# Cross attention on one core: finer and coarser counts in the loop, and another order of the opening

### Which function is being tuned?

```python
def _L0_xattn_ref(query, key, value, Wq, bq, Wk, bk, Wv, bv, Wo, bo, ln_gamma, ln_beta):
    ...
    q = (query @ Wq + bq).reshape(b, sq, N_HEAD, KEY_DIM)
    k = (key @ Wk + bk).reshape(b, key.shape[1], N_HEAD, KEY_DIM)
    v = (value @ Wv + bv).reshape(b, value.shape[1], N_HEAD, VALUE_DIM)
    scores = jnp.einsum('bqhd,bkhd->bhqk', q, k) / TEMP
    attn = jax.nn.softmax(scores, axis=-1)
    out = jnp.einsum('bhqk,bkhd->bqhd', attn, v).reshape(b, sq, N_HEAD * VALUE_DIM)
    out = out @ Wo + bo + residual
    ...
x = x + _L0_xattn_ref(_layernorm(x, axis=-1), ctx_1024, ctx_1024, ...)
x = x + _L0_attn_ref(_layernorm(x, axis=-1), ...)
x = x + _L0_ffn_ref(_layernorm(x, axis=-1), ...)
```

### What does the change do?

In the loop:
- ScalarE raises its count for the upper halves of q after two pieces (one row half `hp` of the bank) instead of after four, and VectorE waits for each two. The order of the pieces is `hp` outside, `i` inside.
- TensorE waits for the folded heads two at a time, ahead of the scores that read them, instead of for the last four ahead of all scores.
- TensorE raises `scores_done` once a step instead of after each bank, VectorE takes all four peaks in one reduction, and it normalises with one multiply by a broadcast reciprocal instead of four.
- In step 7 VectorE writes the context's lower half ahead of the peaks instead of after them.

In the opening:
- x is loaded first, then the first column halves of Wq and Wk, the biases of q, Wq's second half, context 0, the other contexts, Wk's second half, and the small tensors, Wv and Wo behind. Before, both weights and eight small loads came ahead of x.
- Wk's first eight heads are turned by matmuls with the identity into the banks of the scores, four heads between the two q products and four between the folds; the other eight are turned in steps 0 and 1 of group 0, through the ring. One matmul is issued for each half of the rows, so a head comes out twice, above and below.
- Contexts 1 to 3 are transposed behind the folds, the product for qbk moves to step 0 of group 0.
- The sums of Wq times bk are made on GpSimd by a tree of additions, instead of on VectorE by a reduction.

```diff
-LINKS_PER_GROUP = 47
+LINKS_PER_GROUP = 39
...
     if kind == -1:
-        out += [("ctxT", b) for b in range(GB)]
         out.append(("xT",))
         out += [("q", 1, m) for m in range(2)]
+        out.append(("ctxT", 0))
         out += [("fold", 1, h) for h in range(HALF)]
-        out.append(("qbk",))
+        out += [("ctxT", b) for b in range(1, GB)]
         return out
     for s in range(STEPS):
         half, b = divmod(s, GB)
+        if kind == 0 and s == 0:
+            out.append(("qbk0",))
+        if kind == 0 and s < 2:
+            out += [("wk", 2 * s), ("wk", 2 * s + 1)]
...
+        sp.dma_start(x_in[:, :, :], x_ap(x_tiles, 0)).then_inc(x_loaded, 16)
+        load_w("L0_xattn_Wq", wq_raw, 0, wq_in)
+        load_w("L0_xattn_Wk", wk_raw, 0, wk_in)
+        sp.dma_start(biases[:, 0], t["L0_xattn_bk"].partition_broadcast(P)).then_inc(bk_in, 16)
+        sp.dma_start(bq[:, :], t["L0_xattn_bq"].rearrange("(m p) -> p m", p=P),
+                     allow_slow_non_contiguous=True).then_inc(bq_in, 16)
         sp.dma_start(bq_low[:, :], t["L0_xattn_bq"].rearrange("(h d) -> d h", d=DK),
...
+        load_w("L0_xattn_Wq", wq_raw, 1, wq_in)
...
+        def weights_by_bk(c):
+
+            src = wq_raw[:, c, :] if c < DC else biases[:, 1]
+            nc.gpsimd.tensor_tensor(products[:, 0], src, biases[:, 0], ALU.mult).then_inc(wqb_step, 1)
+            pool.wait_ge(wqb_step, WQB_STEPS * c + 1 + (c == DC))
+            n = DK // 2
+            parts = products[:, 0].rearrange("p (h d) -> p h d", d=DK)
+            for i in range(WQB_STEPS - 1):
+                out = parts[:, :, 0:n] if n > 1 else wqb[:, c, :].unsqueeze(2)
+                nc.gpsimd.tensor_tensor(out, parts[:, :, 0:n], parts[:, :, n:2 * n], ALU.add).then_inc(wqb_step, 1)
...
         def q_upper(g, half, m):
...
-            for i in range(2):
-                for hp in range(2):
+            for hp in range(2):
+                for i in range(2):
                     pair = target * PAIRS + 2 * m + i
                     last = nc.scalar.activation(
                         q_st[0:DK, 4 * m + 2 * i + hp, :], bank[DK * hp:DK * hp + DK, i * GT:(i + 1) * GT],
                         ACT.Identity, bias=bq[DK * hp:DK * hp + DK, pair:pair + 1])
-            last.then_inc(hi_done, 1)
+                last.then_inc(hi_done, 1)
...
         def q_lower(g, half, m):
 
             k, _ = place(g, ("q", half, m))
-            dve.wait_ge(hi_done, nth_hi(g, ("q", half, m)))
             target = 1 - half
-            for i in range(2):
-                for hp in range(2):
+            for hp in range(2):
+                dve.wait_ge(hi_done, nth_hi(g, ("q", half, m, hp)))
+                for i in range(2):
...
         def peaks(g, s):
 
 
-            for j in range(2):
-                dve.wait_ge(scores_done, 2 * (STEPS * g.at + s) + j + 1)
-                last = nc.vector.tensor_reduce(peak[:, s % 2, 2 * j:2 * j + 2],
-                                        scores[:, s % 2, j, :].rearrange("p (i k) -> p i k", i=2), AX_X, ALU.max)
-                if j == 0:
-                    last.then_inc(dve_step, 1)
-                    chain[1] += 1
-            link(last)
+            dve.wait_ge(scores_done, STEPS * g.at + s + 1)
+            link(nc.vector.tensor_reduce(peak[:, s % 2, :],
+                                         scores[:, s % 2, :, :].rearrange("p j (i k) -> p (j i) k", i=2), AX_X, ALU.max))
...
             link(nc.vector.reciprocal(rinv[:, s % 2, :], rsum[:, s % 2, :]))
-            for p in range(PAIRS):
-                last = nc.vector.tensor_scalar(probs[:, s % 2, p, :], probs[:, s % 2, p, :],
-                                               rinv[:, s % 2, p:p + 1], None, ALU.mult)
-            last.then_inc(probs_done, 1)
+            nc.vector.tensor_tensor(probs[:, s % 2], probs[:, s % 2],
+                                    rinv[:, s % 2, :].unsqueeze(2).broadcast_to([P, PAIRS, SK]),
+                                    ALU.mult).then_inc(probs_done, 1)
...
+                if s == STEPS - 1 and g.next:
+                    ctx_lower(g, b)
                 if g.cur:
                     peaks(g, s)
-                if half == 1 and g.next:
+                if g.kind == 0 and s < 2:
+                    for i in range(2 * s, 2 * s + 2):
+                        wk_lower(g, i)
+                if half == 1 and g.next and s < STEPS - 1:
                     ctx_lower(g, b)
...
+        def wk_heads(bank, h):
+
+            for e in range(2):
+                for c in range(DC):
+                    for low in range(2):
+                        last = nc.tensor.matmul(
+                            bank[low * DK:(low + 1) * DK, (e * DC + c) * P:(e * DC + c + 1) * P],
+                            wk_raw[:, c, (h + e) * DK:(h + e + 1) * DK], ident[:, :], start=True, stop=True)
+            return last
...
         def do_scores(g, s):
             half, b = divmod(s, GB)
-            if b == 0:
-
-                for h in range(HALF - RING, HALF):
-                    if half == 0:
-                        wait_freed(pe, g, ("fold", 1, h), -1)
-                    else:
-                        wait_freed(pe, g, ("fold", 0, h))
...
             for p in range(PAIRS):
+                if b == 0:
+
+                    for h in (2 * p, 2 * p + 1):
+                        if half == 0:
+                            wait_freed(pe, g, ("fold", 1, h), -1)
+                        else:
+                            wait_freed(pe, g, ("fold", 0, h))
...
-                if p % 2:
-                    last.then_inc(scores_done, 1)
+            last.then_inc(scores_done, 1)
...
             if g.kind == -1:
-                for b in range(GB):
+                do_xT(g)
+                pe.wait_ge(wq_lo_done, 1)
+                do_q(g, 1, [0])
+                pe.wait_ge(wk_in[0], 16)
+                for j in range(2):
+                    wk_heads(scores[:, j // 2, j % 2, :], 2 * j).then_inc(setup_T, 1)
+                do_q(g, 1, [1])
+                do_ctxT(g, 0)
+                pe.wait_ge(setup_lo, 2)
+                do_fold(g, 1, range(HALF // 2))
+                for j in range(2, 4):
+                    wk_heads(scores[:, j // 2, j % 2, :], 2 * j).then_inc(setup_T, 1)
+                pe.wait_ge(setup_lo, 4)
+                do_fold(g, 1, range(HALF // 2, HALF))
+                for b in range(1, GB):
                     do_ctxT(g, b)
-                do_xT(g)
-                do_q(g, 1)
-                do_fold(g, 1, range(HALF))
-                pe.wait_ge(wqb_done, 1)
-                do_qbk(g)
                 continue
...
+                if g.kind == 0 and s == 0:
+                    pe.wait_ge(wqb_done, 1)
+                    do_qbk(g, ("qbk0",))
+                if g.kind == 0 and s < 2:
+                    for i in range(2 * s, 2 * s + 2):
+                        do_wkT(g, i)
```

More of the change, by code:

```diff
@@ L43 @@
 EARLY = 2
-LINKS_PER_GROUP = 47
+LINKS_PER_GROUP = 39
+WQB_STEPS = 7
 Opening = namedtuple("Opening", "load start step")
@@ L198, in cross_attention @@
     wstage = pc[:, :, :, :].rearrange("p c h n -> p (c h n)")
+    wk_raw = wstage[:, 0:2048].rearrange("p (c n) -> p c n", c=DC)
+    wq_raw = wstage[:, 2048:4096].rearrange("p (c n) -> p c n", c=DC)
     biases = oT[:, :, :].rearrange("p h n -> p (h n)").rearrange("p (i n) -> p i n", i=2)
@@ L202, in cross_attention @@
     scores = scores_banks[:, :, :].rearrange("p (s i) n -> p s i n", s=2)
-    weights_in = sem("weights_in")
+    wq_in = [sem(f"wq_in{i}") for i in range(2)]
+    wk_in = [sem(f"wk_in{i}") for i in range(2)]
     small_in = sem("small_in")
-    biases_in = sem("biases_in")
+    bq_in = sem("bq_in")
+    bk_in = sem("bk_in")
+    bq_wide_in = sem("bq_wide_in")
     wqb_done = sem("wqb_done")
+    wq_hi_done = sem("wq_hi_done")
+    wq_lo_done = sem("wq_lo_done")
     pool_setup = sem("pool_setup")
@@ L238, in cross_attention @@
     ring_turns = Turns(ring_order, -1, GROUPS)
-    SPLIT = ("ctxT", "xT", "fold", "pt")
-    hi_turns = Turns(lambda k: [i for i in ring_order(k) if i[0] in SPLIT or i[0] == "q"], -1, GROUPS)
+    SPLIT = ("ctxT", "xT", "fold", "pt", "wk")
+    hi_turns = Turns(lambda k: [(*i, n) if i[0] == "q" else i for i in ring_order(k)
+                                if i[0] in SPLIT or i[0] == "q" for n in range(2 if i[0] == "q" else 1)],
+                     -1, GROUPS)
     def place(g, key, groups_on=0):
@@ L326, in sync, with load_w @@
[L326 to L331, removed]
+        def load_w(name, raw, half, done):
+            cols = slice(half * HALF * DK, (half + 1) * HALF * DK)
+            sp.dma_start(raw[:, :, cols], t[name][:, cols].rearrange("(c p) n -> p c n", p=P)).then_inc(done[half], 16)
@@ new lines, in sync @@
+        sp.dma_start(x_in[:, :, :], x_ap(x_tiles, 0)).then_inc(x_loaded, 16)
[4 more added lines that the diff above has]
+                     allow_slow_non_contiguous=True).then_inc(bq_in, 16)
```

(186 more changed lines are left out.)

18 lines of the change are left out of this document (removed).

### Where does the old version spend its time?

One profiled execution on the slowest core, in us unless ns is written; L12 is line 12 of the kernel. 1 busy time (PEld: TensorE's weight loads), 2 busy tenths in 40 slices (PEclk: granted clock), 3 DMA queues, 4 the chain that ended last, 5 costly groups with the idle time before them and its releaser, 6 DMA issues. The chain is left out here.

```text
span 2331.5 us, 48890 instructions
## 1 busy us (share of the span) xinstructions
PE 2136.7 (92%) x16724; PEld 1862.6 (80%) x16725; DVE 1592.2 (68%) x3520; ACT 1286.1 (55%) x3078; POOL 689.4 (30%) x653
## 2 busy tenths in 40 slices
PE   4899999999999999999999999779896996999997
PEld 4788888888888888888888888667775885888886
DVE  6668667667667677676676676568885755666665
ACT  4655556556565565565555565356665334555554
POOL 1011011010010010010010110257775174777775
PEclk8999999999999999999999999989998998999999
DMA  4000010010010010010100100262225231333333
GB/s 142 5 24 23 9 31 18 13 31 18 13 31 13 18 31 13 18 31 0 31 22 9 31 9 1 64 220 76 79 79 170 64 100 33 54 54 54 54 54 44
DMA packets 102671, 104.39 MB, mean 45 GB/s; under 512 B 14033, under 2 KB 92625, under 8 KB 102609
## 3 DMA queue, kind: packets, MB, share of 16 engines
q1 hardware_dynamic: 86736, 84.62, 11.6%
q0 software_dynamic: 15872, 18.95, 5.2%
HBM read 72.73 MB, written 30.81 MB: 44 GB/s over the span
## 5 line engine op out<-in xcount | busy, mean ns | idle before, releaser
L484 ACT ACTIVATE probs<-banks,nbias 128x256 f32<-128x256 f32 x512 | 235.6, 474 | 181.1 <-DVE nbias L623 179.3
L816 PE MATMUL banks<-ctxT_hi,qk_hi 128*128 128x256 f32 x1024 | 300.4, 293 | 11.8 <-DVE qk_lo L565 10.6
L816 PE MATMUL banks<-ctxT_hi,qk_lo 128*128 128x256 f32 x1024 | 289.9, 283 | 0.0
L816 PE MATMUL banks<-ctxT_lo,qk_hi 128*128 128x256 f32 x1024 | 288.7, 282 | 0.0
L565 DVE TENSOR_TENSOR pT_lo<-banks,pT_hi 128x512 fp32r<-128x512 f32 x256 | 166.4, 686 | 162.6 <-ACT pT_hi L451 161.6
L451 ACT ACTIVATE qk_hi<-banks 128x512 fp32r<-128x512 f32 x256 | 139.6, 612 | 155.1 <-PE banks L860 152.2
L404 POOL TENSOR_TENSOR rstd<-mv,power 128x2 f32<-128x2 f32 x32 | 22.1, 692 | 674.9 <-DVE mv L665 674.9
L816 PE MATMUL banks<-pT_hi,ctx_hi 128*128 128x512 f32 x512 | 206.9, 404 | 8.6 <-DVE ctxT_lo L565 5.8
L565 DVE TENSOR_TENSOR qk_lo<-banks,qk_hi 128x512 fp32r<-128x512 f32 x256 | 159.2, 683 | 78.5 <-ACT qk_hi L451 78.4
L816 PEld LDWEIGHTS banks<-ctxT_hi,qk_hi 128*128 128x128 f32 x1024 | 193.9, 189 | 15.5 <-issue 13.9
L816 PE MATMUL banks<-pT_hi,ctx_lo 128*128 128x512 f32 x512 | 201.3, 393 | 0.0
(11 more groups left out here) (255 smaller groups left out, 6074.0 us busy)
## 6 DMA issues: line engine op xcount, KB each, us to landing
ctx_raw<-in_ctx_dram SPq DMA_DIRECT2D x64, 256.0 KB, 2.7
experts_w<-in_L_ffn_We_dram SPq DMA_DIRECT2D x24, 512.0 KB, 8.0
x_in<-in_x_dram SPq DMA_DIRECT2D x16, 256.0 KB, 2.8
x_again<-in_x_dram SPq DMA_DIRECT2D x16, 256.0 KB, 2.9
x_stream<-z SPq DMA_DIRECT2D x16, 256.0 KB, 2.2
s_x<-x_stream SPq DMA_DIRECT2D x32, 128.0 KB, 2.1
s_x_again<-x_stream SPq DMA_DIRECT2D x32, 128.0 KB, 2.1
x_normalised<-s_xl SPq DMA_DIRECT2D x32, 128.0 KB, 1.7
```

The costliest lines, as they stand in the source:

```text
L484: nc.scalar.activation(probs[:, s % 2, p, :], scores[:, s % 2, p // 2, (p % 2) * SK:(p % 2 + 1) * SK], ACT.Exp, bias=nbias[:, s % 2, p:p + ...
L816: last = nc.tensor.matmul(out, a, b, start=(n == 0), stop=(n == 3 * len(pairs) - 1))
```

### How fast was the old version?

| | |
|---|---|
| median of 3 runs | 2333.84 us (2331.68 to 2334.49) |
| the profiled execution | 2333.49 us, its span 2331.5 us |
| TensorE (PE) busy | 2136.7 us, 92% |
| VectorE (DVE) busy | 1592.2 us, 68% |
| ScalarE (ACT) busy | 1286.1 us, 55% |
| GpSimd (POOL) busy | 689.4 us, 30% |
| granted TensorE clock, mean | 0.979 |

### Did it help?

Faster: a run takes 1.6% less time than it did.

The changed kernel takes 2295.24 us (median; 2293.45 to 2297.97) against 2332.76 us, a ratio of 0.9841 (0.9824 to 0.9858): 37.5 us faster. Both medians are of four executions. The forecast was 2291 us, within 2276 to 2313.

A forecast was written before the change was run, and what follows sets the result against it. TensorE was taken as the limit in the cross attention's loop, busy 573.9 of 600 us, so only its waits could be won. 2334 - 35 (loop) - 11 (opening) = 2288, put at 2291 us for reappearing waits, range 2276 to 2313.

The forecast's parts named there:

- The wait behind q: Cross attention loop, transposes of probs behind q_st: count after two pieces starts VectorE about 1.0 us earlier, leaving 0.3 us.
- The 27 to 31 us: Loop: gain expected from the earlier count for q's halves over 31 places where the transposes wait for q_st.
- The waits for the folded heads: Loop, scores behind qk_lo: heads counted pair by pair hide 0.7 us in each of 15 groups, 11 us.
- The context's lower half ahead of the peaks: Loop, wait for ctxT_lo: writing it ahead of the peaks may give 0.4 us each, 6 us at most.
- The broadcast multiply and the peaks: Loop, VectorE: one multiply costs about what four take, one peak reduction what two do; idle time absorbs both.
- strongest way to slower: Loop: later peaks and whole multiply delay exps 0.7 us at 128 steps; up to 90 us less 46, 2378 us; slower 0.04.
- The opening: Before the loop: x and Wq's first half loaded first put q at 11 us, scores at 36, 15 us earlier.
- 4 us given back in group 0: Group 0: turning the other heads there costs about 4 us of the opening's 15 us.
- the 11 us of the sum: Opening's net gain in the forecast: 15 us earlier scores less about 4 us in group 0.
- The loop's sum: Cross attention loop: 35 us taken as the gain of all its changes together.
- a further 3 us off the whole gain: Whole kernel: some waits will reappear elsewhere, so 2291 us is forecast instead of 2288.

### Why the forecast came out, and which of its terms were wrong

**The main cause.** The 37.5 us come from two places. The new opening is worth about 14 us, measured in a kernel that has the new opening and, of the loop, only the broadcast multiply: its first store of z came 13.1 us ahead of before. The rest, 23.5 us by difference, is the finer counts and the other changes of the loop, where a group of 89.90 us became one of 88.44 us. Of these the finer count for q's halves, with its order of the pieces, carries most: with it alone put back the kernel took 2329.7 us, 34 us more than the changed kernel's 2295.2. The wait for the folded heads two at a time comes next: with the old wait, for all four ahead of the scores, the kernel took 2316.6 us, 21 us more. These two amounts can't be added: their sum is 55 us, and the whole change, which also has parts that cost time, gave 37.5. No run has both put back.

**The wait behind q.** The forecast said that VectorE would begin q's lower halves 1.0 us earlier and that 0.3 us of TensorE's 1.3 us would stay. The trace has 0.2 us or less left, and taking the count out brings 1.35 us back. The mechanism was right. The 27 to 31 us measured 34, of which some 3 are two more falls of the clock; a steady group is 1.98 us longer, as the forecast's twice 1.0 us has it.

**The waits for the folded heads.** The forecast gave 11 us. The mechanism was right (the wait of 0.72 us is back), the size too small: 21 us. A steady group is 0.96 us longer and not 0.73, what the difference is stays open, and some 3 us are the clock: four long groups against two.

**The context's lower half ahead of the peaks.** The forecast gave up to 6 us of gain. This term failed: the move costs time. With only this order put back the kernel took 2282.0 us, 13 us less, and every group 87.87 us instead of 88.44. By the timeline, the subtraction of 0.6 us stands ahead of the peak and so ahead of ScalarE's exps. Its copies of pc and the upper halves of the folds follow, and TensorE waits three times 0.5 us. VectorE's row of work in step 7 of the changed kernel:

```profile
453.38 2.15 DVE L815 SCALAR_TENSOR_TENSOR z<-z,mv,gamma 128x256 f32<-128x256 f32 x2
455.57 0.88 DVE L818 SCALAR_TENSOR_TENSOR z<-z,rstd,x_again 128x256 f32<-128x256 f32 x2
456.48 1.29 DVE L622 TENSOR_TENSOR pT_lo<-banks,pT_hi 128x512 fp32r<-128x512 f32 x2
457.69 0.17 DVE L685 RECIPROCAL rinv<-rsum 128x4 f32<-128x4 f32 x1
457.89 1.22 DVE L686 TENSOR_TENSOR probs<-probs,rinv 128x1024 f32<-128x1024 f32 x1
459.03 0.68 DVE L622 TENSOR_TENSOR ctxT_lo<-banks,ctxT_hi 128x512 fp32r<-128x512 f32 x1
459.63 1.21 DVE L659 TENSOR_REDUCE peak<-banks 128x4 f32<-128x1024 f32 x1
```

No line has an idle time: behind q, VectorE works without a gap until the peaks, though it is only 69% busy over the whole span. So it is VectorE that sets the pace there, and TensorE's removed wait of step 6 partly comes back in step 7. With the old order of step 7 it comes back as one wait of 1.62 us for the context's bank, where in the kernel before it was 0.41.

**The first line of that row is a cost that the forecast lacked.** The two multiplies of z took 0.97 us before and 2.15 us now. Before, GpSimd's subtraction for the context ran from 476.21 to 477.47 us, under the lower halves of q, which read PSUM, and z began at 477.17. Now z begins at 453.38, and GpSimd works here, by its own timeline:

```profile
453.20 0.61 POOL L406 CAST ctx_hi<-ctx_raw 128x512 fp32r<-128x512 f32 x1 [19.27 <-PE banks L876]
453.89 1.35 POOL L408 TENSOR_TENSOR ctx_lo<-ctx_raw,ctx_hi 128x512 fp32r<-128x512 f32 x1
```

With q's count put back z takes 0.97 us again. Earlier by 1 us, VectorE runs into GpSimd: 1.2 us of VectorE's time a group. This agrees with the Trainium skill, "GPSIMD Engine Reference", section "Specifications", which lists GpSimd's SBUF interfaces as shared with VectorE and in contention with instructions of two SBUF inputs. What the 1.2 us cost the whole kernel, no run separates.

**The broadcast multiply and the peaks.** The forecast took both as free. The multiply isn't, in the old loop: a group of the new opening with it took 90.41 us instead of 89.90, some 7 us over 13 groups. The single reduction of the peaks is a small gain: with two reductions a group took 88.79 instead of 88.44 us. The forecast's strongest way to slower, exps late by 0.7 us at each step, didn't come about: in most steps VectorE isn't free when the scores are done. Ahead of its 128 peaks it waited for TensorE for 7.4 us in all, and a steady group became shorter (88.44 us against 89.90).

**The opening.** The forecast had the first scores 15 us earlier, at 36 us, and 4 us given back in group 0. With the new opening and the old counts (one for all of q's pieces in a bank, one wait for all four heads) they came 19.5 us earlier, at 31.3 us, and about 5.4 us went back by the first store (19.5 - 13.1, less 1.0 for the multiply). So both terms were too small, and the 11 us of the sum measured 14. The changed kernel has its first scores at 27.9 us, 22.9 us earlier. The further 3.4 us come from the finer counts, which act in the opening too and which the forecast counted for the loop alone: with q's count alone put back the first scores begin at 30.9 us.

**The loop's sum.** The forecast's own terms for the loop add up to 44 to 48 us; it took 35 for them, without saying why, and took a further 3 us off the whole gain for waits that reappear. 37.5 - 14 leaves 23.5. So the loop was over-estimated by 11.5 us and the opening under-estimated by 3. That 2291 lay near 2295.2 is partly luck: the two errors and the 3 us taken off have nothing to do with each other, and the waits that did reappear, in step 7, came from a move that was forecast as a gain. The forecast also took a group as about 100 us, where the stores say 89.9; since its waits were counted by place and not by time, this did no harm.

### What carries over to other kernels?

A wait that is removed from the limiting engine is only won as far as the next engine isn't itself without a gap there: look for a row of instructions with no idle time behind the place, and keep what sits in it ahead of another engine's work short. Count gains against the stores or other marks of each turn of the loop, not against listed waits: with the old order of step 7 alone put back, TensorE's waits there were longer (1.62 us against 1.46) and the group was shorter (87.87 us against 88.44). And before one part of a change is judged alone, check that its run has no new cost of its own, such as a loop whose instructions are loaded in every turn.

### What did the runs show of the hardware?

**Instruction loading.** The new opening with the old loop made VectorE stand for 4.4 to 4.7 us in each turn, with 65 more packets on an instruction queue, and took 2401.2 us against 2332.8 before. The same loop behind the old opening, and a loop of 24 instructions fewer a turn behind the new one, had neither. That place and length together decide is what these runs suggest; how they do wasn't tried. The Trainium skill, "Runtime: NRT & Kernel Launch", section "Instruction fetch mechanics", says that a taken branch to a page of instructions outside the two that an engine holds forces a load before it goes on. The packets and the stall agree with it. So a shorter loop on VectorE had a value that no busy time shows: with the old loop the new opening lost time.

**TensorE's clock.** Two of the thirteen groups of the changed kernel were 1.6 us longer. The busy times behind the three waits, in one of the two longer groups (columns as in the table of busy times):

```profile
549.00:555.00 6.00, 4.56 (x28) 3.53 (x26) 3.69 (x9) 5.21 (x15) 1.89 (x2) 1.00 0.17 47
...
556.00:557.00 1.00, 1.00 (x9) 1.00 (x9) 0.99 (x4) 0.00 (x0) 0.00 (x0) 0.74 0.00 0
557.00:558.00 1.00, 1.00 (x7) 1.00 (x6) 0.42 (x3) 0.44 (x1) 0.00 (x0) 0.50 0.00 0
558.00:559.00 1.00, 1.00 (x6) 1.00 (x5) 0.69 (x1) 0.74 (x2) 0.00 (x0) 0.50 0.00 0
559.00:560.00 1.00, 1.00 (x7) 1.00 (x6) 0.92 (x3) 0.01 (x1) 0.00 (x0) 0.55 0.00 0
```

TensorE was busy for 4.56 of 6 us, then the granted clock fell to 0.50, 1.2 GHz, while it was fully busy, and came back to 1.00, 2.4 GHz. In the group before, it was busy for 4.54 of 6 us in the same place and the clock stayed at 1.00. The waits don't decide it by themselves. With the three waits gone (the old order of step 7) none of the 13 groups had a fall, and with the old wait for the heads added to them four groups had one; but with two reductions of the peaks, the same three waits (0.56, 0.49 and 0.47 us) made no fall in any of the 13 groups, and the kernel before, with more idle time of TensorE in a group, had none either. One fall lengthens a group by 1.6 us, more than the three waits themselves took. The stall of 4.4 to 4.7 us in the new opening with the old loop was followed by a fall in all 13 groups. The Trainium skill, "TensorE: Matmul & The Clock Gate", section "Part 1: The HAM clock gate", gives these two levels, with the throttled one as the default that activity releases; the trace agrees on the levels. What decides between a group with a fall and one without stays open.
